# Attention in a macaron block: probabilities and values split into fp32r parts and multiplied with 128-column weights, two heads behind

### What does this kernel compute?

```python
H, HEAD_DIM, E = 8, 64, 8          # heads, features of all heads, features of one head
x = x + 0.5 * ffn(layernorm(x))
x = x + attn(layernorm(x))
x = x + 0.5 * ffn(layernorm(x))

def attn(x):                        # x is (8, 256, 512)
    qk = (x @ Wqk_w.T + Wqk_b).reshape(b, n, H, E, 2)
    q, k = qk[..., 0], qk[..., 1]   # both to (b, H, n, E)
    v = (x @ Wv_w.T + Wv_b).reshape(b, n, H, E)          # to (b, H, n, E)
    p = softmax(einsum('bhqd,bhkd->bhqk', q, k)) / 8
    return einsum('bhsl,bhlv->bhsv', p, v) @ Wo_w.T + Wo_b   # heads joined first

def ffn(x):                         # 8 experts of 512 x 512, the top 2 of each token
    weight = softmax of the two largest of x @ gate_w
    return sum over the two experts of weight * (x @ expert_w[expert])
```

### What was edited?

The exponential of a head is taken twice from the same bank, once in f32 and once rounded to fp32r (`p_hi`); GpSimd subtracts the two (`p_lo`). The values are kept as an fp32r part and a remainder, side by side with the column of ones, in a weight tile of 128 columns per head and half sequence that is zero elsewhere. All four heads of a group now accumulate in the same PSUM region: a head's product is four fp32r matmuls of 128x128 by 256 columns. `weighted` runs two heads behind the scores, across the border of a step, with three buffers for each of the probability tiles. VectorE copies and splits the values, normalises the input (before: ScalarE, L465) and adds the two value parts of the result. The new tiles lie in the space of the last two experts' weights, which are loaded and split again for the second expert stage. The tail's work of a step is moved one head later.

```diff
+LENT = E - 2
+BUF = 3
...
-        nmean = sb("nmean", [P, B], F32)
-        vaug = [sb(f"vaug{n}", [P, B, H, KR], F32) for n in range(2)]
+        space = sb("space", [P, D], F32)
...
-        probs = [fbuf[:, 4 + n, :] for n in range(2)]
+        lent = slice(LENT * DC * D, E * DC * D)
+        v_wide = [w_hi[:, lent][:, n * B * H * P:(n + 1) * B * H * P] for n in range(2)]
+        p_hi = [w_lo[:, lent][:, n * D:(n + 1) * D] for n in range(BUF)]
+        p_lo = [w_lo[:, lent][:, (BUF + n) * D:(BUF + n + 1) * D] for n in range(BUF)]
+        probs = [fbuf[:, 4, :], fbuf[:, 5, :], w_raw[:, lent][:, 2 * BUF * D:(2 * BUF + 1) * D]]
+        def v_columns(n, at, width):
+            return v_wide[n].rearrange("p (g m) -> p g m", m=P)[:, :, at:at + width]
...
-                for v in vaug:
-                    nc.gpsimd.memset(v[:, :, :, DH + 1:KR], 0.0).then_inc(s_ones, 1)
-                    nc.gpsimd.memset(v[:, :, :, DH:DH + 1], 1.0).then_inc(s_ones, 1)
+                pool.wait_ge(F[0]["mm"], NT)
+                for v in v_wide:
+                    nc.gpsimd.memset(v.bitcast(F32), 0.0).then_inc(s_ones, 1)
+                pool.wait_ge(s_ones, 2)
+                for n in range(2):
+                    nc.gpsimd.memset(v_columns(n, DH, 1).bitcast(F32), 1.0).then_inc(s_ones, 1)
...
-                if has(j, 1):
-                    i = j + 1
-                    pool.wait_ge(A["bias"], 4 * i + 4)
-                    if j >= 0:
-                        pool.wait_ge(A["s"], H * i + 1)
-                    nc.gpsimd.tensor_copy(vaug[i % 2][:, :, :, 0:DH], v_s).then_inc(A["v"], 1)
-                if j > -3 and has(j, 3):
-                    scales(j + 3)
+                for h in range(H):
+                    if has(j, 0):
+                        n = H * j + h
+                        pool.wait_ge(A["p_hi"], n + 1)
+                        nc.gpsimd.tensor_tensor(p_lo[n % BUF], probs[n % BUF], p_hi[n % BUF].bitcast(F32),
+                                                ALU.subtract).then_inc(A["p_lo"], 1)
+                    if has(j, 3) and h == 4:
+                        scales(j + 3)
...
                     if core:
                         act.wait_ge(A["st"], H * j + h + 1)
-                        if lo > 0 or h >= 2:
-                            act.wait_ge(A["pv"], H * j + h - 1)
-                        else:
-                            act.wait_ge(F_st[0][h], 16 * ROUNDS)
-                        nc.scalar.activation(probs[h % 2], bank[6 + h % 2][:], ACT.Exp).then_inc(A["exp"], 1)
-                    if front and h == 1 and f:
-                        normalise(f)
...
+                        if k == 1 and first and s < 2:
+                            act.wait_ge(s_again[s], 16)
+                            for n in range(2):
+                                at = (LENT + s) * DC * D + n * WH
+                                nc.scalar.copy(w_hi[:, at:at + WH], w_raw[:, at:at + WH]).then_inc(s_hi_again, 1)
...
+            act.wait_ge(A["pv"], H * BATCH)
+            for e in range(LENT, E):
+                load_expert(e, s_again[e - LENT])
...
+                    if k == 1 and g in (LENT - 3, LENT - 2):
+                        low_parts(g + 3, 2 * LENT, s_hi_again, s_lo_again)
+                    if k == 0 and g == NT - 1:
+                        attention_norm(0)
...
+            def attention_norm(f, blocks=range(B)):
+                for b in blocks:
+                    if b == 0:
+                        dve.wait_ge(A["rstd"], f + 1)
+                        if f:
+                            dve.wait_ge(A["tr"], B * f)
+                    nc.vector.tensor_scalar(xn2[b], tile(B * f + b), mv_a[:, b, 0:1], rstd[:, b:b + 1],
+                                            ALU.subtract, ALU.mult).then_inc(A["xn"], 1)
+            def wide_v(i):
+                v = v_s.rearrange("p b h c -> p (b h) c")
+                if i >= 2:
+                    dve.wait_ge(A["pv"], H * (i - 1))
+                elif i == 0:
+                    dve.wait_ge(s_ones, 4)
+                hi, lo = v_columns(i % 2, 0, DH), v_columns(i % 2, DH + 1, DH)
+                nc.vector.tensor_copy(hi, v).then_inc(A["v_hi"], 1)
+                dve.wait_ge(A["v_hi"], i + 1)
+                nc.vector.tensor_tensor(lo, v, hi.bitcast(F32), ALU.subtract).then_inc(A["v_lo"], 1)
...
+                    if front and f and h in (0, 1):
+                        attention_norm(f, (h,))
+                    if scored and h == 1:
+                        dve.wait_ge(A["bias"], 4 * s + 4)
+                        wide_v(s)
...
+                        o_heads = o_s.rearrange("p b (h c) -> p (b h) c", c=DH)
+                        nc.vector.tensor_reduce(o_heads, po[:, :, 0:2 * (DH + 1)].rearrange("p n (r c) -> p n c r", r=2)[:, :, 0:DH, :],
+                                                AX.X, ALU.add).then_inc(A["sum"], 1)
                         dve.wait_ge(A["rec"], t + 1)
+                        dve.wait_ge(A["sum"], t + 1)
                         nc.vector.scalar_tensor_tensor(
-                            out=o_s.rearrange("p b (h c) -> p (b h) c", c=DH), in0=po[:, :, 0:DH], scalar=1.0 / HD ** 0.5,
+                            out=o_heads, in0=o_heads, scalar=1.0 / HD ** 0.5,
                             in1=rden[:].unsqueeze(2).broadcast_to([P, B * H, DH]), op0=ALU.mult, op1=ALU.mult).then_inc(A["o"], 1)
...
-                def weighted(h):
-                    pe.wait_ge(A["exp"], H * j + h + 1)
-                    r, at = KR * (h % HS), (h // HS) * SEQ
+                def weighted(of, h):
+                    n, at = H * of + h, (h // HS) * SEQ
+                    pe.wait_ge(A["p_lo"], n + 1)
                     for kb in range(B):
-                        mm = nc.tensor.matmul(bank[2][r:r + KR, at:at + SEQ], vaug[odd][:, kb, h, :],
-                                              probs[h % 2][:, kb * SEQ:(kb + 1) * SEQ], start=(kb == 0), stop=(kb == B - 1))
+                        at_v = (kb * H + h) * P - KR * (h % HS)
+                        v = v_wide[of % 2][:, at_v:at_v + P]
+                        for part in (p_hi, p_lo):
+                            mm = nc.tensor.matmul(bank[2][:, at:at + SEQ], v, part[n % BUF][:, kb * SEQ:(kb + 1) * SEQ],
+                                                  start=(h % HS == 0 and kb == 0 and part is p_hi),
+                                                  stop=(h % HS == HS - 1 and kb == B - 1 and part is p_lo))
                     mm.then_inc(A["pv"], 1)
...
-                        if h >= 2:
-                            pe.wait_ge(A["exp"], H * j + h - 1)
+                        if h >= 2 or lo > 0:
+                            pe.wait_ge(A["p_hi"], H * j + h - 1)
                         scores(bank[6 + h % 2], kt[odd], qt[odd], h).then_inc(A["st"], 1)
...
-                    if core and h >= 1:
-                        if h == 1:
-                            pe.wait_ge(A["v"], j + 1)
+                    if tail and h < 2:
+                        weighted(t, H - 2 + h)
+                    if core and h >= 2:
+                        if h == 2:
+                            pe.wait_ge(A["v_lo"], j + 1)
                             if lo > 0:
                                 pe.wait_ge(A["ot_sb"], j)
-                        weighted(h - 1)
-                    if tail and h == 1:
+                        weighted(j, h - 2)
+                    if tail and h == 2:
...
-                if core:
-                    weighted(H - 1)
```

More of the change, by code:

```diff
@@ L167, in build @@
         s_ones, s_lanes = sem("s_ones"), sem("s_lanes")
+        s_again, s_hi_again, s_lo_again = [sem(f"s_again{e}") for e in range(2)], sem("s_hi_again"), sem("s_lo_again")
         A = {n: sem("a_" + n) for n in (
-            "clean", "bn", "stat", "eps", "rstd", "shift", "nmean", "xn", "tr", "xt", "qkv", "bias", "v", "qk_hi", "qk_lo",
-            "kq_tr", "kq_sb", "s", "max", "m_hi", "m_lo", "q2_tr", "q2_sb", "st", "exp", "pv", "ot_sb", "o_nat", "rec", "o",
+            "clean", "bn", "stat", "eps", "rstd", "xn", "tr", "xt", "qkv", "bias", "v_hi", "v_lo", "qk_hi", "qk_lo",
+            "kq_tr", "kq_sb", "s", "max", "m_hi", "m_lo", "q2_tr", "q2_sb", "st", "exp", "p_hi", "p_lo", "pv", "ot_sb", "o_nat",
+            "rec", "sum", "o",
             "o_tr", "o_sb", "proj", "x2")}
@@ L340, in ffn @@
                         scales(0)
-                        attention_ones()
+                if k == 0:
+                    attention_ones()
             def scales(i):
@@ L388, in turned_weights, with load_expert @@
                 nc.scalar.copy(wo_b[0:HD, :], bank[2][0:HD, :]).then_inc(s_nat_sb, 1)
-            def load_expert(e):
+            def load_expert(e, loaded):
                 cols = slice(e * DC * D, (e + 1) * DC * D)
                 act.dma_start(w_raw[:, cols].rearrange("p (c n) -> p c n", c=DC),
-                              expert_w[e].rearrange("(c p) n -> p c n", p=P)).then_inc(s_w[e], 16)
```

(58 more changed lines are left out.)

### What did one profiled run look like?

The page is one execution under the profiler, slowest core; times in us unless marked ns, Lnnn a source line. Parts: engine busy times, 40 slices in busy tenths (PEclk is TensorE's granted clock), DMA queues, the critical chain, the costliest instruction groups (busy, mean ns, idle before and its releaser), DMA issues.

```text
span 566.4 us, 9046 instructions
## 1 busy us (share of the span) xinstructions
PE 505.8 (89%) x2794; PEld 368.6 (65%) x2795; DVE 289.0 (51%) x806; ACT 206.2 (36%) x371; POOL 206.6 (36%) x240
## 2 busy tenths in 40 slices
PE   0897799999999998999999999889769999999980
PEld 0665578888888875555555644357558888888860
DVE  3778795224353656546645345467752212435254
ACT  0337533333333435644653543333003333333320
POOL 6300477666675511001000000220025656767630
PEclk9998999999999999999999999989789999999995
DMA  8789445457776211101000000052024455878756
GB/s 257 265 303 319 147 150 168 167 177 269 224 251 207 94 38 37 38 1 39 1 1 0 1 1 1 1 186 103 12 64 141 158 175 169 283 262 308 240 184 222
DMA packets 35760, 80.21 MB, mean 142 GB/s; under 512 B 5916, under 2 KB 5932, under 8 KB 35730
## 3 DMA queue, kind: packets, MB, share of 16 engines
q0 software_dynamic: 12576, 37.36, 20.6%
q1 hardware_dynamic: 18930, 34.09, 17.5%
q10 hardware_dynamic: 4224, 8.39, 4.4%
HBM read 50.45 MB, written 33.03 MB: 147 GB/s over the span
## 4 chain that ended last, share of the span: by engine, by line
PE 83%; DVE 6%; DMA 5%; ACT 2%; issue 2%; SPq 0%; ACTq 0%; POOLq 0%; DVEq 0%
PE bank L1004 13%; PE bank L1006 13%; PE bank L1005 13%; PE bank L1049 11%; PE bank L893 11%; PE bank L915 5%; PE bank L1035 5%; PE bank L1106 4%; PE bank L1061 3%; PE bank L899 2%; PE bank L1029 2%; DMA xres<-in_L_attn_x 2%; DMA fbuf<-xn_rows,row_int 1%; DMA fbuf<-y_rows 1%; ACT fbuf L487 1%
## 5 line engine op out<-in xcount | busy, mean ns | idle before, releaser
L317 POOL DMA_INDIRECT fbuf<-xn_rows,row_int x78 | 79.8, 1023 | 138.5 <-DVE row_int L725 77.6
L1004 PE MATMUL bank<-w_hi,rbuf 128*128 x312 | 130.0, 417 | 0.4 <-DVE rbuf L754 0.3
L754 DVE TENSOR_TENSOR rbuf<-bank,rbuf 128x512 fp32r<-128x512 f32 x78 | 54.0, 692 | 144.8 <-ACT rbuf L438 144.7
L1005 PE MATMUL bank<-w_lo,rbuf 128*128 x312 | 123.0, 394 | 0.0
L1006 PE MATMUL bank<-w_hi,rbuf 128*128 x312 | 122.9, 394 | 0.0
L444 ACT COPY fbuf<-bank 128x512 f32<-128x512 f32 x78 | 45.8, 587 | 166.6 <-PE bank L1006 166.6
L323 POOL DMA_INDIRECT y_rows<-fbuf,row_int x78 | 88.1, 1130 | 37.5 <-issue 20.7
L893 PE MATMUL bank<-ident,fbuf 128*128 128x128 f32 x504 | 80.3, 286 | 22.6 <-DVE fbuf L541 16.9
L893 PEld LDWEIGHTS bank<-ident,fbuf 128*128 128x128 f32 x504 | 62.1, 146 | 42.4 <-issue 27.9
L795 DVE TENSOR_REDUCE rmax<-bank 128x2 f32<-128x512 f32 x64 | 42.8, 689 | 68.2 <-PE bank L1035 68.1
L1049 PE MATMUL bank<-fbuf,vaug 128*32 128x256 f32 x256 | 66.8, 384 | 4.4 <-ACT fbuf L487 4.4
(11 more groups left out here) (138 smaller groups left out, 475.4 us busy)
## 6 DMA issues: line engine op xcount, KB each, us to landing
fbuf<-y_rows SPq DMA_DIRECT2D x44, 256.0 KB, 3.8
xn_rows<-fbuf SPq DMA_DIRECT2D x32, 256.0 KB, 2.4
w_raw<-in_L_ffn_expert_w ACTq DMA_DIRECT2D x8, 1024.0 KB, 8.7
xres<-in_L_attn_x SPq DMA_DIRECT2D x4, 1024.0 KB, 11.6
out<-xres SPq DMA_DIRECT2D x16, 256.0 KB, 4.5
o_t<-y_rows SPq DMA_DIRECT2D x12, 256.0 KB, 5.5
fbuf<-y_rows SPq DMA_DIRECT2D x4, 512.0 KB, 5.6
fbuf<-xn_rows,row_int POOLq DMA_INDIRECT x78, 3.5
```

Source lines behind the costliest of these rows:

```text
L317: nc.gpsimd.indirect_dma_start(out=row[g % U], out_offset=None, in_=xn_rows, in_offset=bass.IndirectOffsetOnAxis(ap=row_int[:, g:g + 1], a ...
L754: nc.vector.tensor_tensor(xt_lo[s], bank[s][:], xt_hi[s].bitcast(F32), ALU.subtract).then_inc(F[k]["lo"], 1)
L1004: nc.tensor.matmul(bank[U + s][:], xt_hi[s][:, cols], w_hi[:, w_cols(off, c)], start=(c == 0), stop=False)
L1005: nc.tensor.matmul(bank[U + s][:], xt_hi[s][:, cols], w_lo[:, w_cols(off, c)], start=False, stop=False)
```

### How fast was the old version?

| | us |
|---|---|
| median of 3 runs | 569.41 (569.28 to 569.97) |
| the profiled execution | 568.1, span 566.4 |
| TensorE busy (PE) | 505.8, 89% of the span |
| VectorE busy (DVE) | 289.0, 51% |
| ScalarE busy (ACT) | 206.2, 36% |
| GpSimd busy (POOL) | 206.6, 36% |
| share of PE in the chain that ended last | 83% |

### Faster or slower?

New time over old: 1.0154, so slower.

The changed kernel takes 577.91 us (median of 6 runs, 574.88 to 581.25) against 569.35 us (568.67 to 570.20) before: a ratio of 1.0154, 95% interval 1.0131 to 1.0177. It is slower by 1.5%, and the forecast was 552.5. A ratio leaves out the runs of a kernel that lie over 1.5% above its fastest one. The profiled execution took 580.87 us, with a span of 579.0.

The account below looks back on a forecast made before the run. TensorE was taken to bound the attention; 14 us saved in six full steps and about 3.5 in two shorter ones, less 1 us for drain and expert reload, some 17 us, gave 569.4 to 552.5 us, range 544 to 562.

Parts of the forecast that it names:

- TensorE sets the pace there: Attention: TensorE bounds a full step, 19.39 us busy of a 20 us stretch at full clock, ACT 10.06, DVE 11.21.
- The value product saves 0.46 us a head, 3.7 us a step: Attention on TensorE: 0.98 us in four f32 records becomes four fp32r matmuls of 0.13 us, 0.52 us a head.
- TensorE waits about 1.3 us more at the border of a step: Step end: ScalarE's two exponentials and three bank copies precede the next maxima scores, so PE waits about 1.3 us.
- The net of 2.4 us in full steps, 3.5 us in the two shorter ones: Attention: net saving 2.4 us in each of six full steps, 14 us, plus about 3.5 us in two shorter ones.
- GpSimd's subtraction, 1.4 us a head: Attention on GpSimd: 2.7 ns a column makes 1.4 us, 11 us a step, which does not fill the step.
- The forecast's way to a slower kernel: Attention: subtractions of 2.8 us make over 22 us a step, GpSimd limits, near 590 us; chance of slower 0.09.
- busy at a full clock: Attention before the change: TensorE's 110 instructions of a full step, 19.39 us busy at full clock in 20 us.
- The forecast's sum: Whole kernel: 14 us and about 3.5 us saved, 1 us lost in drain and reload, some 17 us: 552.5.

### Why was the prediction wrong?

The prediction was 552.5 us, from 569.4; measured were 577.9. The main cause is TensorE's clock: the changed kernel spent about 67 us of the attention at the lower of its two levels, where the kernel before spent about 3 us, behind its last output projection. A step is one turn of the attention's loop over its eight heads, and the output projection, done once in each, marks the same event in every step.

- **TensorE sets the pace there.** Right in the main. It was busy 98 of 105 us between 228 and 333 us. But at the border of a step the chain that ended last ran for about 7 of 18.6 us over the exponentials, GpSimd's subtraction and VectorE's norm.
- **The value product saves 0.46 us a head, 3.7 us a step.** Right in kind, wrong in size. I took 0.13 us for an fp32r matmul of 256 columns with 128x128 weights, from a row with 512 columns; it took 0.168. So the four matmuls of a head cost 0.67 us instead of 0.52, and a step saves 8 x (0.98 - 0.67) = 2.5 us. Over eight steps the missing 1.2 us make 9.6 us.
- **TensorE waits about 1.3 us more at the border of a step.** Too much: its idle time rose by 0.5 us, from 0.59 to 1.11 us a step. A full step at full clock took 18.6 us, 1.4 less than before, so of the 2.5 us saved another 0.6 went back inside TensorE's busy time; no row here shows where. Part of the wait was not foreseen: VectorE's norm stands ahead of the maxima, and took 0.98 us beside GpSimd's subtraction, 0.54 with the subtraction left out.
- **The net of 2.4 us in full steps, 3.5 us in the two shorter ones.** The full steps gained 1.4. The shorter ones ran at half clock, so their gain was not seen.
- **GpSimd's subtraction, 1.4 us a head.** It took 1.34, and GpSimd was not the limit. The forecast's way to a slower kernel, eight subtractions of 2.8 us, did not happen.
- **What the prediction left out.** It read "busy at a full clock" off the kernel before and carried the full clock over to a kernel with other work and other waits. This step failed and decided the sign. At half clock the last three steps took 53.8 us instead of 41.2. The start of the attention lost 5 us more, with 12 us at half clock in it; about 3 of the 5 were lost in the first half of these, ahead of the first new value product. By the four full steps at full clock (74.45 us in place of 79.94) the changed kernel would have been faster than before, by an estimate of 5 us or more; the half clock turned that round. No run shows the changed kernel as it is at a full clock throughout.

Three runs carry this. With GpSimd's subtraction and the f32 exponential taken out, and all of TensorE's matmuls kept, the kernel was 12.1 us ahead of the old one in the attention's fifth step; then the clock fell for some 50 us, 11 us of the lead were lost, and it ended at 568.7 us (ratio 0.9986). With about 28 us of useless matmuls spread over the steps of the changed kernel, the clock stayed full from 235 to 374 us and the time was 576.3 us, no slower than without them, although the four steps that ran at full clock either way got 4.4 us longer. And in the old kernel, three more copies per step on ScalarE, 12 us of waiting in all, cost 31 us, with the clock down to a mean of 0.56 in the last steps.

The forecast's sum, put right: 552.5 + 9.6 for the matmul leaves 15.8 us to the measured 577.9. That is an estimate of what the half clock cost, with the smaller misses in it.

The Trainium skill, TensorE: Matmul & The Clock Gate, section "A second HAM failure mode: psum-queue depth-cycling", tells of a kernel in which short idle times between groups of matmuls let the clock swing between full and half. The trace of the old kernel with added copies agrees: its mean clock was 0.84, 0.89 and 0.56 in successive stretches, in the first two with full clock between short pieces at half. The run without the f32 exponential and the subtraction is another case: TensorE was as busy as before the change (39.24 of 40 us and 39.88 of 41 ahead of the drop), and the clock fell.

The Trainium skill, GPSIMD Engine Reference, section 4.1 "Engine selection", puts two-operand elementwise work at about twice VectorE's time. The traces agree: 1.34 us for 512 columns, where VectorE's subtraction of 1024 took 1.22, so 2.2 times. The Trainium skill, GPSIMD Engine Reference, section 2 "Architecture", says that GpSimd's read port is shared with VectorE. The norm's 0.98 us with the subtraction and 0.54 us without it agree.

What stays open: that the new kind of work helps the clock to fall is inferred from the run without the f32 exponential and the subtraction, and which part of it does is not shown. The new value product is fp32r where the old one was f32 (0.168 us a matmul of 256 columns against 0.245 a record), and its weights have 128 columns in place of 32. None of these was tried alone. Nor is it shown why the clock held over four full steps of this work and then fell, nor why it then stayed at half for 54 us in one piece with TensorE busy for 50 of 55 us.

### What carries over to other kernels?

Where TensorE is the limit, a change that makes its work lighter can cost it the full clock, as here: before summing savings, price a stretch at half clock as a rival outcome. Compare the granted clock of each stage first, and then the steps at equal clock; the start of one matmul per step tells the two effects apart. Take the price of a matmul from a row with the same columns and the same weight size, as 256 columns (0.168 us) did not cost half of 512 (0.23).

### What did the runs show of the hardware?

- A 256-column fp32r matmul took 0.168 us with 128x128 weights and 0.108 with 32x128 weights, both at full clock. One of 512 columns with 128x128 weights took 0.23 us, 0.02 more than twice 0.108.
- In the run with one exponential and no subtraction, TensorE's clock fell to half with TensorE busy 97 to 98% of the 80 us ahead. In the run with useless matmuls all through the steps it was busy 100 of 100 us from 235 us on and the clock stayed full up to 374 us.
- Runs of one kernel differ in how much of them is at half clock, and the longer ones in the main have the lower mean clock: the changed kernel took 574.88 us at 0.928 and 581.25 at 0.919 (but 577.67 at 0.930). The kernel before, whose attention is at full clock, stayed within 1.5 us over six runs.
- VectorE's 512-column norm took 0.54 us with the subtraction left out, and 0.98 on average and up to 1.45 beside GpSimd's subtraction.
- The clock can fall in one execution and not in another of the same instructions: in the changed kernel it was at half for 7 us from 208 us on, and in the kernel that differs only behind that point it was full there.
